# Second self-attention: VectorE sums for the last head pair, a regrouped last output projection, an earlier norm, a split wait

### Which function is being tuned?

```python
# x: 2 x 1024 x 256, ctx: 2 x 64 x 192; layers L0 .. L3, one after the other, all f32
def L2(x, cond):
    h = layernorm(x)                            # 16 heads of 64
    x = attention(h, h, sa_wq, sa_wk, sa_wv, sa_wo, sa_bo) + x      # "attention2"
    h = layernorm(x)                            # "n8"
    x = attention(h, cond, ca_wq, ca_wk, ca_wv, ca_wo, ca_bo) + x   # "cb"
    h = layernorm(x)                            # "n9"
    p = h @ ff_w1 + ff_b1
    return p[..., :1024] * gelu(p[..., 1024:]) @ ff_w2 + ff_b2 + x
def L3(x, sent): ...                            # cross attention "cc", norm "n10"
# attention(): softmax(q k^T / 8) v, all heads side by side, @ wo + bo
```

### What does the change do?

In the last pair, the sums from unit 5 on (u = 5, 6, 7 and 9 to 15) are adds of VectorE instead of GpSimd. The last group's projection is written by pair instead of by tile, into four banks of two token tiles each (three of `ring`, one of `s2`): pairs 12 to 14 for all eight tiles first, with `den` of the last half between tiles 1 and 2, then pair 15; VectorE adds two tiles at a time. In the context block TensorE waits for `kbd` alone ahead of `m2`, and for `vbd` ahead of `vw2`. The first norm n8 of the chain is computed by VectorE and GpSimd in the context block, into buffers that the chain's `h` now names, and small memsets stand in for its steps in the chain.

```diff
@@ -1590,6 +1590,10 @@
 
+        shared = lambda n, u: n == PAIRS - 1 and u >= 5
+
+        last_bank = lambda bk: ring[bk] if bk < RING else s2[(den_order(PAIRS - 1, 1) + 1) % 2][:, 0]
+
         bank_of_step = (0, 1, 2, 0, 1, 2)
@@ -1734,6 +1738,11 @@
                 ins.then_inc(pv_made, 1)
+
+            def last_step(t, i, start):
+                n = PAIRS - GROUP + i
+                return te.matmul(last_bank(t // 2)[:, C * (t % 2):C * (t % 2) + C], aT[:, n % SLOTS, t * P:(t + 1) * P],
+                                 wo_w[:, n % 8, :], start=start, stop=i == GROUP - 1 and t % 2 == 1)
 
@@ -1776,9 +1785,19 @@
                 values(*divmod(g, U))
-            den(PAIRS - 1, 1)
+            te.wait_ge(a_made, 2 * (PAIRS - 1))
+            te.wait_ge(wo_added, 1 + TB * (PAIRS // GROUP - 1))
             for t in range(TB):
-                project_out(PAIRS // GROUP - 1, t)
+                if t == 2:
+                    den(PAIRS - 1, 1)
+                for i in range(GROUP - 1):
+                    last_step(t, i, t % 2 == 0 and i == 0)
+            for t in range(TB):
+                if t % 4 == 0:
+                    te.wait_ge(a_made, 2 * (PAIRS - 1) + 1 + t // 4)
+                ins = last_step(t, GROUP - 1, False)
+                if t % 2:
+                    ins.then_inc(wo_made, 1)
 
@@ -1811,7 +1830,7 @@
                         rstd_of(TB, n7_moments, n7_rstd, n7_moments_made, n7_shifted, n7_rstd_made)
-                    if kt == 0:
+                    if kt == 0 or shared(n, u):
                         continue
@@ -1963,9 +1982,23 @@
                         add_out(group, t)
+                    if shared(n, u) and u % 8:
+                        half, kt = divmod(u, 8)
+                        dve.wait_ge(s2_free, order_of(n, u) + 1)
+                        if kt == 1:
+                            dve.wait_ge(s2_made, den_order(n - 1, half) + 1)
+                            other = probs[(U * n + u - 1) % KEPT]
+                        else:
+                            dve.wait_ge(sums, 7 * (2 * n + half) + kt - 1)
+                            other = total[half]
+                        dve.tensor_tensor(out=total[half][:], in0=other[:], in1=probs[(U * n + u) % KEPT][:],
+                                          op=ALU.add).then_inc(sums, 1)
             divide(PAIRS - 1, 1)
-            for t in range(TB):
-                add_out(PAIRS // GROUP - 1, t)
+            for bk in range(TB // 2):
+                dve.wait_ge(wo_made, TB * (PAIRS // GROUP - 1) + bk + 1)
+                x = e.x[:, TB + 2 * bk:TB + 2 * bk + 2, :]
+                dve.tensor_tensor(out=x, in0=last_bank(bk).rearrange("p (t c) -> p t c", t=2), in1=x,
+                                  op=ALU.add).then_inc(wo_added, 1)
 
@@ -2071,6 +2104,13 @@
                 names += [f"{g}.m{d}" for d in range(KC)] + [f"{g}.vw{b}" for b in range(B)]
+
+        n8_stats, n8_moments, n8_rstd, n8_power = (
+            sb(f"n8_{n}", shape) for n, shape in (("stats", [P, 4, 6]), ("moments", [P, 4, 2]), ("rstd", [P, 4]),
+                                                  ("power", [P, 4])))
+        n8_stats_made, n8_moments_made, n8_power_set, n8_shifted, n8_rstd_made = (
+            sem(f"n8_{n}") for n in ("stats_made", "moments_made", "power_set", "shifted", "rstd_made"))
+        n8_x = lambda s, t: e.x[:, TB * s + t, :]
         pe, ev = Steps(sem("ctx2_tensor"), names), Steps(sem("ctx2_scalar"), names)
@@ -2100,6 +2140,13 @@
                                pattern=[[64, 2]], channel_multiplier=-1).then_inc(gp.sem, gp.one("second"))
+            pool.memset(n8_power[:], -0.5).then_inc(n8_power_set, 1)
+            pool.wait_ge(n8_power_set, 1)
+            pool.wait_ge(n8_moments_made, 1)
+            pool.tensor_tensor(out=n8_rstd[:], in0=n8_moments[:, :, 1], in1=e.eps[:].to_broadcast([P, 4]),
+                               op=ALU.add).then_inc(n8_shifted, 1)
+            pool.wait_ge(n8_shifted, 1)
+            pool.tensor_tensor(out=n8_rstd[:], in0=n8_rstd[:], in1=n8_power[:], op=ALU.pow).then_inc(n8_rstd_made, 1)
 
@@ -2118,6 +2165,20 @@
                 ins.then_inc(dv.sem, dv.one(name))
+            for s in range(B):
+                for t in range(2):
+                    ins = dve.bn_stats(n8_stats[:, 2 * s + t, :], n8_x(s, t))
+            ins.then_inc(n8_stats_made, 1)
+            dve.wait_ge(n8_stats_made, 1)
+            for i in range(4):
+                ins = dve.bn_aggr(n8_moments[:, i, :], n8_stats[:, i, :])
+            ins.then_inc(n8_moments_made, 1)
+            dve.wait_ge(n8_rstd_made, 1)
+            for s in range(B):
+                for t in range(2):
+                    i = 2 * s + t
+                    dve.tensor_scalar(e.n8_h[s][:, t, :], n8_x(s, t), n8_moments[:, i, 0:1], n8_rstd[:, i:i + 1],
+                                      ALU.subtract, ALU.mult)
 
@@ -2192,7 +2253,7 @@
                 if g == 0:
-                    te.wait_ge(dv.sem, dv.value("vbd"))
+                    te.wait_ge(dv.sem, dv.value("kbd"))
                     for b in range(B):
@@ -2203,6 +2264,7 @@
                                 ins.then_inc(pe.sem, pe.one(n))
+                    te.wait_ge(dv.sem, dv.value("vbd"))
                     for b in range(B):
@@ -2268,11 +2330,13 @@
         ch = Chain(nc, ctx, "c2", te_steps, dve_steps, act_steps,
-                   ["n8.shifted", "n8.rstd", "cb.probs0", "cb.probs1", "n9.shifted", "n9.rstd", "cc.probs0", "cc.probs1"], e.biases2.shape[1])
+                   ["n8.shifted", "n8.rstd", "cb.probs0", "cb.probs1", "n9.shifted", "n9.rstd", "cc.probs0", "cc.probs1"], e.biases2.shape[1],
+                   h=e.n8_h)
         tail = Tail(nc, ctx, ch, "c2_tail", ["x.last"] + norm_steps("n10") + ["out"], ["n10.shifted", "n10.rstd"], e.tail_h)
         PIECE = 512
         ROWS_MADE = 2 + 5 * (2 * C // PIECE)
         gate, inner = e.gate, ch.pT
+        made = ch.sb("made", [1, 5])
         result = e.result
@@ -2367,7 +2431,10 @@
                 if first:
-                    head(0)
+
+                    for s in range(B):
+                        for k, name in enumerate(norm_steps("n8")):
+                            dve.memset(made[s][:, k:k + 1], 0.0).then_inc(*one(s, name))
                     mask_rows(dve, ch, e.biases2, 2 * C)
@@ -2438,7 +2505,10 @@
                 if first:
-                    norm_gpsimd(pool, ch, e, "n8", 0)
+
+                    for s in range(B):
+                        for k, name in enumerate(("n8.shifted", "n8.rstd")):
+                            pool.memset(made[s][:, 3 + k:4 + k], 0.0).then_inc(ch.pool[s].sem, ch.pool[s].one(name))
                 cross_gpsimd(pool, ch, "cb", i, 1024)
@@ -2498,6 +2568,8 @@
         e.q_bs, e.o_w = sb("q_bs", [P, KC]), sb("o_w", [P, KC, C])
+
+        e.n8_h = [e.vcol[:].rearrange("p b c d -> p (b c d)").rearrange("p (t c) -> p t c", c=C), e.o_w[:]]
         e.biases0, e.biases2 = biases, biases[:, 0:2 * C + B * 512]
```

More of the change, by code:

```diff
@@ L735, with __init__ @@
 class Chain:
-    def __init__(self, nc, ctx, label, te, dve, act, pool, bias_columns, xc=None):
+    def __init__(self, nc, ctx, label, te, dve, act, pool, bias_columns, xc=None, h=None):
         self.nc = nc
@@ L747, in __init__ @@
         self.sb = sb
-        self.h, self.hT = sb("h", [P, 2, C]), sb("hT", [P, KC, 256])
+        self.h, self.hT = h or sb("h", [P, 2, C]), sb("hT", [P, KC, 256])
         self.stats, self.moments, self.rstd = sb("stats", [P, 2, 6]), sb("moments", [P, 2, 2]), sb("rstd", [P, 2])
```

### Where does the old version spend its time?

The page is one execution under the profiler, slowest core; times in us unless marked ns, Lnnn a source line. Parts: engine busy times, 40 slices in busy tenths (PEclk is TensorE's granted clock), DMA queues, the critical chain, the costliest instruction groups (busy, mean ns, idle before and its releaser), DMA issues. The chain is left out here.

```text
span 2248.3 us, 27005 instructions
## 1 busy us (share of the span) xinstructions
PE 2059.3 (92%) x10558; PEld 1227.8 (55%) x10558; DVE 1120.4 (50%) x2001; ACT 947.7 (42%) x1443; POOL 774.3 (34%) x511
## 2 busy tenths in 40 slices
PE   5989998798988999999999999999997889899997
PEld 2544444576676754444544454445434867676675
DVE  4666662624445357756455545554542053535353
ACT  4356666233333425555455545554553422222221
POOL 1212100212223126666466646664673011111121
PEclk9999999899998989999999999999999989999999
DMA  7723332000000021000000000000001500000000
GB/s 154 135 31 47 43 54 67 15 1 1 1 1 1 1 64 41 27 1 1 1 1 1 1 1 1 1 1 1 1 1 50 142 7 0 10 1 9 0 10 10
DMA packets 48205, 52.75 MB, mean 23 GB/s; under 512 B 14730, under 2 KB 38988, under 8 KB 47668
## 3 DMA queue, kind: packets, MB, share of 16 engines
q1 hardware_dynamic: 48084, 51.11, 10.9%
HBM read 41.24 MB, written 8.80 MB: 22 GB/s over the span
## 5 line engine op out<-in xcount | busy, mean ns | idle before, releaser
L1825 POOL TENSOR_TENSOR total<-total,pr 128x1024 f32<-128x1024 f32 x192 | 465.3, 2424 | 234.6 <-ACT pr L2021 216.7
L2021 ACT ACTIVATE pr<-sc 128x1024 f32<-128x1024 f32 x256 | 259.8, 1022 | 267.2 <-PE sc L1716 264.6
L1846 DVE TENSOR_REDUCE pmax<-ring 128x1 f32<-128x512 f32 x512 | 314.4, 682 | 98.3 <-PE ring L1664 98.3
L1716 PE MATMUL sc<-q_full,k_full 64*128 64x512 f32 x1024 | 295.0, 589 | 0.0
L1734 PE MATMUL o<-pr,v_pair 128*64 128x512 f32 x1024 | 247.7, 605 | 0.0
L1664 PE MATMUL ring<-k_round,q_round 64*128 64x512 f32 x512 | 213.9, 568 | 6.0 <-DVE k_round L1840 2.0
L629 ACT ACTIVATE probs<-s 128x512 f32<-128x512 f32 (+1 forms) x304 | 163.6, 575 | 106.5 <-PE s L342 59.6
L1029 POOL TENSOR_TENSOR c_scores<-c_scores,c_total 128x1024 f32<-128x1024 f32 (+1 forms) x48 | 77.0, 1614 | 318.9 <-DVE c_total L985 318.9
L463 DVE TENSOR_REDUCE row_max<-s 128x1 f32<-128x640 f32 (+3 forms) x128 | 127.5, 1020 | 52.8 <-PE s L324 52.6
L1664 PEld LDWEIGHTS ring<-k_round,q_round 64*128 64x128 f32 x512 | 78.5, 189 | 137.4 <-DVE pmax L1846 115.3
L1716 PEld LDWEIGHTS sc<-q_full,k_full 64*128 64x128 f32 x1024 | 129.0, 191 | 26.3 <-issue 17.1
(11 more groups left out here) (321 smaller groups left out, 3507.7 us busy)
## 6 DMA issues: line engine op xcount, KB each, us to landing
qk_dram<-qk_parts SPq DMA_DIRECT2D x32, 192.0 KB, 2.7
q_stack<-qk_dram SPq DMA_DIRECT2D x48, 128.0 KB
k_stack<-qk_dram SPq DMA_DIRECT2D x48, 128.0 KB
x<-in_x SPq DMA_DIRECT2D x4, 512.0 KB, 7.7
region<-in_L_xattn_mlp_w SPq DMA_DIRECT2D x2, 1024.0 KB, 7.0
region<-in_L_xattn_ff_w SPq DMA_DIRECT2D x1, 2048.0 KB, 19.2
out<-region SPq DMA_DIRECT2D x8, 256.0 KB, 2.2
region<-in_L_xattn_sa_wo SPq DMA_DIRECT2D x1, 1024.0 KB, 8.1
```

The costliest lines, as they stand in the source:

```text
L1716: ins = te.matmul(s2[at % 2][:, j], kf[n % 2][head[j], keys], qf[n % 2][head[j], halves[half]], start=False, stop=True)
L1825: pool.tensor_tensor(out=total[half][:], in0=other[:], in1=probs[at % KEPT][:], op=ALU.add).then_inc(sums, 1)
L1846: dve.tensor_reduce(part_max[:, j, t, half:half + 1], ring[bank_of_max(i)][:], AX.X, ALU.max).then_inc(s1_free, 1)
L2021: act.activation(probs[here % KEPT][:], s2[at % 2][:], ACT.Exp).then_inc(s2_free, 1)
```

### How fast was the old version?

| what | before |
|---|---|
| time, median of 3 | 2248.85 us |
| the profiled execution's own time | 2250.27 us |
| its span in the trace | 2248.3 us |
| granted TensorE clock, mean | 0.964 |
| busy PE / VectorE / ScalarE / GpSimd | 2059.3 / 1120.4 / 947.7 / 774.3 us |
| last value matmuls of attention2 start | 1699.22 us |
| first TensorE instruction of the context block | 1729.92 us |
| first VectorE instruction of the last chain | 1795.20 us |

### Faster or slower?

Change in run time: -1.0%.

The kernel after takes 2227.34 us (median of 4 runs, 2225.14 to 2229.03), the kernel before 2248.94 us in the same series; ratio 0.9895, interval 0.9883 to 0.9906. About 22 us are gone, where 23.1 were forecast.

A forecast was written before the change was run, and what follows sets the result against it. The prediction took three serial stretches to set the time where the change acts: end of attention2 12.7 us, context block 5.2, head of the chain 5.2. Together 23.1 us less, so 2225.7 us, range 2221.5 to 2231.

The forecast's parts named there:

- End of the attention: End of attention2: values end near 1701.4, then TensorE runs without a gap to 1716.9 instead of 1729.6; 12.7 us less.
- GpSimd's late total: Last pair: TensorE waits 2.34 us for GpSimd's total of the first half; moving three adds gives about 1.5 us.
- the inversion: End of attention2: inverting and multiplying took 3.3 us and now hides behind 18 projections (7.7 us).
- VectorE's adds: Last pair: an add of 1024 elements estimated at 1.3 us on VectorE, against GpSimd's 2.4.
- Context block: Context block: keys' products stop waiting for vbd and run faster after a shorter gap; together 5.2 us.
- The wait: Context block: the keys' products wait 4.04 us for vbd although kbd was ready; waiting for kbd gives 3.5 us.
- The mis-sized term: Context block: a shorter gap spares part of the slow pace of the keys' products after idle time, 1 to 2.5 us.
- Head of the chain: Head of the last chain: the norm leaves the path, scores start near 1797.4 instead of 1802.08; 5.2 us with the clock.
- half microsecond by the clock: Head of the chain: on top of 4.7 us, perhaps one more by the clock, counted as 5.2 in all.
- The feared loss of clock: Remaining 500 us: denser TensorE work lowers the clock to about 0.91, costing 29 us, ending near 2254; slower: chance 0.01.
- The sum: Whole kernel: 12.7 + 5.2 + 5.2 = 23.1 us less, so 2225.7 us.

### Why was the prediction right, and where it was off?

The main cause of the measured outcome (2248.94 to 2227.34 us) is idle time of TensorE at three places that ran one after the other, and the half-rate clock that followed it; TensorE has as many matmul records after as before (10558). The end of the second attention gave 12.6 us in the traces, the context block 6.1, the head of the last chain 5.3; 2.0 us were lost again ahead of all three.

- **End of the attention, forecast 12.7 us, in the traces 12.6.** The forecast took GpSimd's late total and the inversion off TensorE's path and kept the clock up. In the last pair it wanted 1.5 us and got 1.8 (32.11 to 30.29 us); from the last value matmuls to the next block it wanted 11.2 and got 10.8 (30.70 to 19.92 us). With VectorE's sums alone the end of the attention shrank by 6.5 us and the kernel took 2243.24 us against 2250.11; with the regrouped projection alone it shrank by 9.0 us, and the kernel took 2242.31. 6.5 + 9.0 = 15.5 is more than 12.6, since both fill the same 4.4 us wait for the total. With the divisor first again and every projection waiting for it, but the four banks kept, the stretch grew by 5.9 of the 10.8 us that it had lost, and was within 0.2 us of the kernel with VectorE's sums alone; the banks by themselves bring next to nothing. Whether the old order by tile would do as well, if tiles 0 to 3 waited only for the first half of the last pair, was not tried.
- **VectorE's adds.** They were estimated at 1.3 us from a 512-element product of 0.69, and took 1.22 to 1.29 (2.56 for two, 3.88 for three in a row), where GpSimd's take about 2.4. The overview table of the Trainium skill (Trainium Architecture — The Big Picture, "The five engines, in one table") calls GpSimd 2x slower than VectorE for streaming elementwise work; this case shows 2.35 / 1.22 = 1.9 for single adds.
- **Context block, forecast 5.2 us, measured 6.1.** The wait was sized exactly (3.5 us). The mis-sized term is the clock's: the forecast took between 1 and 2.5 us for the product that follows and counted 1.7; the product fell from 10.01 to 7.41 us, 2.6 less. The granted clock over its first 5 us was 0.50 before and 1.00 after. With context block and norm changed alone the block took the same 59.14 us, so its gain needs nothing of the earlier stage. The clock's price is not fixed, though: with the projection regrouped alone and this block left as it was, the product behind the same 4.04 us wait took 9.04 us, and the block 64.3 instead of 65.2.
- **Head of the chain, forecast 5.2 us, measured 5.3.** The scores start 4.9 us earlier relative to the block. The forecast's half microsecond by the clock hid a range: with the same instructions the stretch took 10.86 us in the trace after and 9.17 in two other kernels, because the clock fell to 0.50 in one and stayed at 1.00 in the others. The gain there is 5.3 or 7.0 us, by the run.
- **The feared loss of clock did not come.** The forecast's way to a slower kernel was a mean granted clock of 0.91 behind the denser work. Behind the changed stages it was 0.95 in both traces (0.966 against 0.964 over the whole span), and the rest of the kernel took 436.4 us against 437.0.
- **The sum.** The forecast was 2225.7 us, 1.6 us under the measured median. The three stretches gave 24.0 us in the traces, 0.9 more than forecast; the medians differ by 21.6. The forecast let everything ahead of the last pair keep its time, and that is the step that missed: in six traces the time up to the last pair lay between 1665.9 and 1669.9 us without any difference in the instructions, and the trace after was 2.0 us later there than the trace before. That the total came so near is in part luck: the 2.0 us lost there and the 0.9 us too little in the context block's term cancel in part.
- **Where the part ahead varies.** The traces show two places. The first TensorE instruction of the second attention came between 797.4 and 801.0 us, and did not follow the edits. From there to the last pair, the kernel before, VectorE's sums alone and the regrouped projection alone took 868.5 to 868.6 us; the kernel after, context block and norm alone, and the kernel after without the order took 870.8 to 871.0. The 2.4 us are clock: behind a wait of 1.9 us the same eight matmul records took 3.70 us in the first three traces, at a granted clock of 1.00, and 5.40 in the others, at 0.51 to 0.56; 32 others near 828 us took 4.9 to 5.0 and 5.7 to 5.8 us.

Left open: whether the change itself costs these 2.4 us. The three slower traces are those with the context block and the norm changed, whose instructions run later; with one trace of each kernel chance is not ruled out.

### What carries over to other kernels?

When an in-order engine ends a stage with a wait, ask which of its remaining work needs only what is already there, and put that ahead of the wait; here 24 of 32 projections needed nothing of the last pair, and four more only its first half. Measure such a change by stretches between events that no edit touches, since here a 5.9 us difference in one stretch showed as 2 to 3 us in the whole times. The gains of two edits that fill the same wait do not add (6.5 and 9.0 us gave 12.6), and taking one wait away can lengthen the next (3.35 to 4.41 us) where the first had covered a table load.

### What did the runs show of the hardware?

- After waits of 4.04 us (context block before), 4.41 (sums alone), 4.50 (old order in four banks) TensorE resumed at a granted clock of 0.50 to 0.57 over the next 4 to 5 us, which is the 1.2 GHz level for all or most of them, and the 64 records of the context product took 2.6 us more for it. With the regrouped projection alone the clock behind the same 4.04 us wait was 0.66 over 5 us, and the product took 1.6 us more than in the kernel after. After gaps of 0.54 us and of 1.67 us it stayed at 1.00. In the four-bank kernel the clock still read 1.00 during the wait itself and was lower only in the next 4 us; with the sums alone it read 0.74 over the wait. The page TensorE: Matmul & The Clock Gate of the Trainium skill ("What's actually happening") has it that the gate passes half or all pulses by how busy the engine was lately; for these long waits the rows agree.
- The length of a gap alone did not decide it: at the head of the last chain, with gaps of 1.1 and 0.7 us, the same instructions ran at 0.50 for 3 us in one trace and at 1.00 in two; inside the second attention, behind a wait of 1.9 us, the same eight records ran at 0.51 to 0.56 in three traces (5.40 us) and at 1.00 in three (3.70 us).
- A change of ScalarE's table from Exp to Ln took 1.28 us, and the next activation followed 0.01 us behind it (1701.83 after a load from 1700.54).
